# Token-major layout behind attention: 95 expert blocks in two chains, with pieces of the shared network between their stages

## The diff under test

Behind attention the residual `acc` now holds tokens on the partitions (8 tiles of 128 tokens x 2048 features). The output projection is made per token tile in four column panels, the first layernorm takes its statistics per token tile with bn_stats and normalises tile by tile, and x1 is transposed in fp32 by TensorE for the gate and for bf16 use. The routing builds three tables with one entry per row of each of 95 slots: the row of the expert's weights (out of bounds where the slot two before had the same expert), the token, and the place of the result. The sorted blocks are dealt to two chains, the first half to even slots and the second half to odd slots; each chain has one buffer for w1 and one for w2, filled by two gathers of 16 KB fp32 rows each. A slot gathers its rows from `xl`, transposes them, multiplies by w1 with the rows stationary, transposes the hidden block, multiplies by w2 and scatters an fp32 result to `yr`, which needs no zeros. The shared network is cut in 128 pieces of sixteen 512-column matmuls: 16 run ahead of the slots, one inside each slot in two halves, and 17 behind them. The tail loads the eight results of each token, sums them with their weights, and takes transposes, fc2, the second layernorm and the store per token tile. The zero fills, `xs`, `meta`, `yl` and the fixed block counts by rank are gone.

```diff
-def rank_cap(r):
-    return min(CAP, T * TOPK // (r + 1))
-def rank_blocks(r):
-    return -(-rank_cap(r) // 128)
-ORDER = [r for pair in zip(range(NE // 2), range(NE - 1, NE // 2 - 1, -1)) for r in pair]
-UNITS = [(q, w, min(4, rank_blocks(r) - 4 * w))
-         for q, r in enumerate(ORDER) for w in range(2) if rank_blocks(r) > 4 * w]
-NU = len(UNITS)
-FIRST = {q: min(u for u in range(NU) if UNITS[u][0] == q) for q in range(NE)}
-LAST = {q: max(u for u in range(NU) if UNITS[u][0] == q) for q in range(NE)}
...
+    r_A = [sb(f"r_A{i}", [128, 1024], BF16, RB + 22336 + 2048 * i) for i in range(2)]
+    r_B = [sb(f"r_B{i}", [128, 8 * 2 * NS], BF16, RB + 26432 + 3072 * i) for i in range(2)]
+    r_big = sb("r_big", [128, 1024], F32, RB)
+    assert RB + 26432 + 6144 <= AB + 79488
+    interb = sb("interb", [128, 4 * 1024], BF16, AB + 32768)
+    w1s = [sb(f"w1s{i}", [128, 8192], BF16, AB + 16384 * i) for i in range(2)]
+    w2s = [sb(f"w2s{i}", [128, 8192], BF16, AB + 46720 + 16384 * i) for i in range(2)]
+    hb = sb("hb", [128, 1024], BF16, AB + 40960)
...
+    def slot_chain(l):
+        return l % 2
+    def quanta(p):
+        s, r = p // 16, p % 16
+        if r < 8:
+            return [[], [("up", 4 * s + r // 2, r % 2)]]
+        pn, t0 = (r - 8) // 2, r % 2 * 4
+        return [[("dn", s, pn, t0), ("dn", s, pn, t0 + 1)],
+                [("dn", s, pn, t0 + 2), ("dn", s, pn, t0 + 3)]]
+    QUANTA = [q for p in range(NPIECE) for hf in range(2) for q in quanta(p)[hf]]
...
+        def piece(p, hf):
+            s, r, u = p // 16, p % 16, p // 2
+            rg = ring[u % NRING]
+            if r % 2 == 0 and hf == 0:
+                t.wait_ge(s_ring[u % NRING], 16 * (u // NRING + 1))
+            if r < 8:
+                key = ("up", 4 * s + r // 2, r % 2)
+                b = QBANK[key]
+                w0 = r % 2 * 512
+                if hf == 0:
+                    take(b, key)
+                for c in range(8 * hf, 8 * hf + 8):
+                    ins = t.matmul(pwin(b), rg[:, c * 128:(c + 1) * 128],
+                                   x1b[:, c * 1024 + w0:c * 1024 + w0 + 512],
+                                   start=(c == 0), stop=(c == DC - 1))
+                if hf == 1:
+                    ins.then_inc(full[b], 1)
+                return
+            for key in quanta(p)[hf]:
+                tt = key[3]
+                b = QBANK[key]
+                take(b, key)
+                if r == 8 and hf == 0 and tt == 0:
+                    for i in range(8):
+                        evicted(("up", 4 * s + i // 2, i % 2))
+                for c in range(4):
+                    ins = t.matmul(pwin(b), interb[:, c * 1024 + tt * 128:c * 1024 + tt * 128 + 128],
+                                   rg[:, c * 512:(c + 1) * 512],
+                                   start=(c == 0), stop=(c == 3))
+                ins.then_inc(full[b], 1)
...
+        for tt in range(NQT):
+            wo(3, tt)
+            if tt >= 2:
+                x1_transp(tt - 2)
+            if tt >= 3:
+                gate(tt - 3)
+            if tt >= 4:
+                logits(tt - 4)
...
+        for p in range(PIECES0):
+            piece(p, 0)
+            piece(p, 1)
+            if PIECES0 - 10 <= p < PIECES0 - 2:
+                table(p - (PIECES0 - 10))
+        def rows_in(l):
+            t.wait_ge(s_xst[l % NXS], 16 * (l // NXS + 1))
+            take("pT1", ("X", l))
+            for k in range(MC):
+                ins = t.transpose(PT["pT1"][:, k * 128:(k + 1) * 128],
+                                  xst[l % NXS][:, k * 128:(k + 1) * 128], ident[:, :])
+            ins.then_inc(full["pT1"], 1)
+        def m1(l):
+            c = slot_chain(l)
+            evicted(("X", l))
+            t.wait_ge(s_w1[c], 32 * (l // 2 + 1))
             for wi in range(2):
                 b = ["pA.0", "pA.1"][wi]
+                take(b, ("m1", l, wi))
...
+        def h_transp(l):
+            take("pT2", ("H", l))
+            evicted(("m1", l, 0))
+            evicted(("m1", l, 1))
+            for k in range(MC):
+                ins = t.transpose(PT["pT2"][:, k * 128:(k + 1) * 128],
+                                  hb[:, k * 128:(k + 1) * 128], ident[:, :])
+            ins.then_inc(full["pT2"], 1)
...
+        for l in range(NS):
+            m1(l)
+            if l + 1 < NS:
+                rows_in(l + 1)
+            piece(PIECES0 + l, 0)
+            h_transp(l)
+            piece(PIECES0 + l, 1)
+            m2(l)
+        for p in range(PIECES0 + NS, NPIECE):
+            piece(p, 0)
+            piece(p, 1)
...
+        def normalise(tt):
+            s.wait_ge(s_ln, 2 * tt + 2)
+            scale_of(tt, mv[:, 2 * tt + 1:2 * tt + 2], 1.0)
+            s.activation(acc[:, tt * 2048:(tt + 1) * 2048], acc[:, tt * 2048:(tt + 1) * 2048],
+                         AF.Identity, scale=rstd[:, tt:tt + 1], bias=nmr[:, tt:tt + 1]
+                         ).then_inc(s_x1, 1)
...
+        def m2_out(l):
+            if l >= 2:
+                s.wait_ge(s_ys[l % 2], 16 * (l // 2))
+            for wi in range(2):
+                b = produced(s, ("m2", l, wi))
+                s.activation(ysb[l % 2][:, wi * 512:wi * 512 + 512], pwin(b), AF.Copy
+                             ).then_inc(done[b], 1)
...
+        cmp = r_cmp[:, :].rearrange("p (l e) -> p l e", e=NE)
+        step(v.tensor_tensor(cmp, each(blk, NE), over(nb, NS), ALU.is_ge))
+        step(v.reduce_sum(ex_of, cmp, axis=AX.X))
+        step(v.tensor_tensor(scr[:, 2:NS], ex_of[:, 2:NS], ex_of[:, 0:NS - 2], ALU.is_equal))
+        step(v.memset(scr[:, 0:2], 0.0))
+        step(v.tensor_scalar(scr, scr, float(NOTOKEN), p0c, ALU.mult, ALU.add))
+        step(v.tensor_scalar(ex_of, ex_of, 128.0, -128.0, ALU.mult, ALU.add))
+        step(v.tensor_tensor(widx[:, :], ex_of, scr, ALU.add))
+        v.sem_inc(s_widx, 1)
+        floor_of(blk, 1.0 / NS, 0.5 / NS - 0.5)
+        floor_of(prev, 1.0 / NS, 0.5 / NS - 0.5)
+        step(v.tensor_tensor(scr, blk, prev, ALU.not_equal))
+        step(v.tensor_scalar(blk, blk, 1.0, None, ALU.add))
+        step(v.tensor_tensor(blk, blk, scr, ALU.mult))
+        step(v.tensor_scalar(blk, blk, -1.0, None, ALU.add))
+        step(v.tensor_scalar(first, first, 128.0, 1.0, ALU.mult, ALU.add))
+        step(v.tensor_tensor(te(val), te(pos), over(first, NQT), ALU.add))
         step(v.tensor_tensor(val, val, cho, ALU.mult))
...
+        def combine(tt):
+            v.wait_ge(s_yt[tt % 2], 128 * (tt // 2 + 1))
+            for k in range(TOPK):
+                w = cwk[:, 8 * tt + k:8 * tt + k + 1]
+                dst = ybf[tt % 2] if k == TOPK - 1 else ysum[tt % 2]
                 if k == 0:
+                    v.tensor_scalar(ysum[tt % 2][:, :], yt[tt % 2][0][:, :], w, None, ALU.mult
+                                    ).then_inc(s_sum, 1)
+                    continue
+                v.wait_ge(s_sum, 7 * tt + k)
+                if k == TOPK - 1 and tt >= 2:
+                    produced(v, ("yT", tt - 2))
+                v.scalar_tensor_tensor(dst[:, :], yt[tt % 2][k][:, :], w, ysum[tt % 2][:, :],
+                                       ALU.mult, ALU.add
+                                       ).then_inc(s_ybf if k == TOPK - 1 else s_sum, 1)
...
-            if h == 0:
-                g.wait_ge(s_const, 6)
-            u0, u1 = NU * h // NH, NU * (h + 1) // NH
-            b0, nb = BLOCK0[u0], BLOCK0[u1] - BLOCK0[u0]
-            g.dma_start(d_xs[b0 * 128:(b0 + nb) * 128].rearrange("(b p) l -> p b l", p=128),
-                        zero[:, :].unsqueeze(1).to_broadcast([128, nb, 1024])
-                        ).then_inc(s_zero, 16)
-        for i in range(NYL):
-            g.dma_start(d_yl[i].rearrange("(p b) (h l) -> p (b h) l", p=128, h=2),
-                        zero_f[:, :].unsqueeze(1).to_broadcast([128, 16, 512])
...
+        def load_w1(l):
+            c = slot_chain(l)
+            gather(w1s[c][:, 0:4096], d_w1[0], widx, l, last_w, s_w1[c])
+            gather(w1s[c][:, 4096:8192], d_w1[1], widx, l, last_w, s_w1[c])
+        def load_w2(l):
+            c = slot_chain(l)
+            for h in range(2):
+                gather(w2s[c][:, h * 4096:(h + 1) * 4096], d_w2[h], widx, l, last_w, s_w2[c])
+        def load_rows(l):
+            gather(xst[l % NXS][:, :], d_xl, tokidx, l, last_tok, s_xst[l % NXS])
+        def load_unit(u):
+            src = d_up[4 * (u // 8) + u % 8] if u % 8 < 4 else d_dn[4 * (u // 8) + u % 8 - 4]
+            g.dma_start(ring[u % NRING][:, :], src).then_inc(s_ring[u % NRING], 16)
+        def send(l):
+            for wi in range(2):
+                read_out(g, ("m2", l, wi))
             g.indirect_dma_start(
...
-        def add_y(u, b):
-            k = BLOCK0[u] + b
-            read_out(g, ("w2", u, b))
-            if k >= NYL:
-                g.wait_ge(s_ys[(k - NYL) % NYB], 16 * ((k - NYL) // NYB + 1))
-            g.indirect_dma_start(
-                out=d_yl[k % NYL],
```

(233 more changed lines are left out.)

1128 lines of the change are left out of this document (405 added, 723 removed).

## What the kernel has to compute

```python
def attn(x):                     # 16 heads of 128, latent k/v of 512
    q = x @ Wq;  kv = x @ Wkv;  k = kv @ Wk;  v = kv @ Wv
    mask = (ki <= qi) & ((qi - ki < 128) | (ki < 16))
    return softmax(where(mask, q @ k.T / sqrt(128), min)) @ v @ Wo

def ffn(x):                      # H 2048, LAT 1024, INTER 1024, 32 experts in 4 groups
    scores = sigmoid(x @ gate_w.T);  sb = scores + gate_bias
    # the 2 groups with the largest sum of their two best sb, then the 8 best experts in them
    cw = 2.5 * (scores of the 8 chosen, divided by their sum), 0 elsewhere
    x_lat = x @ fc1_w.T
    h = relu(einsum('tl,eil->eti', x_lat, w1)) ** 2 * cw.T[:, :, None]
    routed = einsum('eti,eli->tl', h, w2) @ fc2_w.T
    shared = relu(x @ shared_up_w.T) ** 2 @ shared_down_w.T     # inner width 4096
    return shared + routed

x = layernorm(x + attn(x));  x = layernorm(x + ffn(x))
```

## Where the time went without the edit

| what | value |
|---|---|
| median of three runs | 2784.46 us |
| profiled execution | 2791.59 us |
| span of its slowest core (core 1) | 2789.7 us |
| TensorE busy | 2333.6 us, 84% |
| VectorE busy | 910.8 us, 33% |
| ScalarE busy | 686.0 us, 25% |
| GpSimd busy | 842.7 us, 30% |
| moved by DMA | 385.04 MB, 138 GB/s on average |
| chain that ended last | TensorE 67%, DMA 16%, issue 5% |

### One profiled run, no edit

How to read it: one execution, slowest core, us unless ns; L and a number is a source line. 1 busy time by engine, 2 the same in 40 slices (tenths; PEclk the granted TensorE clock), 3 DMA queues, 4 the chain that set the end, 5 groups by cost and what they waited for, 6 DMA issues and landing times.

```text
span 2789.7 us, 35751 instructions; the slowest of 8 cores (2751.1 to 2789.7 us)
## 1 busy us (share of the span) xinstructions
PE 2333.6 (84%) x12688; PEld 1170.4 (42%) x12688; DVE 910.8 (33%) x1427; ACT 686.0 (25%) x1168; POOL 842.7 (30%) x762
## 2 busy tenths in 40 slices
PE   6899979659977777788989999999899999899491
PEld 2455534255433333233444444444454545444230
DVE  0344421451320101102333333333333434333347
ACT  0455510221202011020322232232233323232120
POOL 2111100130024454311334444334343444443003
PEclk9999979858998999899999999999999999999695
DMA  9986776000358676776579888899889999999703
GB/s 174 272 232 186 208 197 111 14 16 1 57 70 107 92 105 108 99 126 109 105 146 168 153 163 161 147 162 173 139 146 158 178 177 178 180 181 174 228 1 120
DMA packets 161031, 385.04 MB, mean 138 GB/s; under 512 B 48048, under 2 KB 51264, under 8 KB 160352
## 3 DMA queue, kind: packets, MB, share of 16 engines
q0 software_dynamic: 109040, 309.77, 64.6%
q1 hardware_dynamic: 51824, 73.00, 8.4%
HBM read 472.63 MB, written 165.38 MB: 229 GB/s over the span
## 4 chain that ended last, share of the span: by engine, by line
PE 67%; DMA 16%; issue 5%; ACT 4%; DVE 4%; another core or an unknown queue 2%; POOL 1%; SPq 0%; ACTq 0%; DVEq 0%; POOLq 0%
PE pA L601 16%; PE pB L618 10%; PE pC L618 9%; PE pA L556 6%; DMA dns<-dn 5%; PE pA L364 4%; DMA ups<-up 3%; PE pA L463 3%; PE pB L569 3%; DMA w2s<-w,widx 2%; PE pC L569 2%; PE pA L529 2%; ACT xT L777 2%; PE pB L515 2%
## 5 line engine op out<-in xcount | busy, mean ns | idle before, releaser
L601 PE MATMUL pA<-xT,w1s 128*128 128x512 bf16 (+23 forms) x3008 | 543.6, 339 | 33.6 <-ACT ub L788 29.3
L788 ACT ACTIVATE ub<-pA 128x512 f32<-128x512 f32 x376 | 223.8, 597 | 897.6 <-PE pA L601 776.4
L1243 POOL DMA_INDIRECT yl<-ysb,meta_i x162 | 264.7, 1634 | 563.7 <-DVE ysb L1072 411.2
L601 PEld LDWEIGHTS pA<-xT,w1s 128*128 128x128 bf16 x3008 | 279.4, 98 | 294.0 <-issue 57.6
L1063 DVE TENSOR_TENSOR hT<-ub 128x512 bf16<-128x512 f32 x376 | 258.7, 692 | 317.7 <-ACT ub L788 295.5
L618 PE MATMUL pB<-w2s,hT 128*128 128x512 bf16 x1296 | 296.9, 383 | 15.7 <-DMA w2s<-w,widx 14.1
L618 PE MATMUL pC<-w2s,hT 128*128 128x512 bf16 x1296 | 295.7, 382 | 2.7 <-DMA w2s<-w,widx 2.7
L556 PE MATMUL pA<-x1b,ups 128*128 128x512 bf16 x1024 | 236.4, 394 | 39.7 <-DMA ups<-up 39.7
L618 PEld LDWEIGHTS pB<-w2s,hT 128*128 128x128 bf16 x1296 | 126.2, 99 | 166.8 <-issue 22.0
L1175 POOL DMA_INDIRECT w1s<-w,widx x128 | 137.7, 1076 | 188.8 <-PE pA L601 142.2
L618 PEld LDWEIGHTS pC<-w2s,hT 128*128 128x128 bf16 x1296 | 126.3, 98 | 153.4 <-issue 6.6
(11 more groups left out here) (195 smaller groups left out, 2256.1 us busy)
## 6 DMA issues: line engine op xcount, KB each, us to landing
xst<-xs SPq DMA_DIRECT2D x30, 1024.0 KB
xs<-zero POOLq DMA_DIRECT2D x7, 2816.0 KB, 20.5
ups<-up POOLq DMA_DIRECT2D x32, 512.0 KB
dns<-dn POOLq DMA_DIRECT2D x64, 256.0 KB
yl<-zero POOLq DMA_DIRECT2D x3, 4096.0 KB, 40.3
yt<-yl SPq DMA_DIRECT2D x24, 512.0 KB, 14.7
xs<-zero POOLq DMA_DIRECT2D x5, 2304.0 KB, 12.1
xst<-xs SPq DMA_DIRECT2D x11, 768.0 KB
```

The lines of the kernel that those rows point to most:

```text
L601: ins = t.matmul(pwin(b)[:, 0:nc_u], w1s[sl][:, lc * 1024 + mi * 128:lc * 1024 + (mi + 1) * 128], xT[u % 2][:, lc * 512:lc * 512 + nc_u], ...
L788: s.activation(ub[mi % 2][:, :], pwin(b), AF.Relu).then_inc(done[b], 1)
L1243: g.indirect_dma_start(out=d_yl[k % NYL], out_offset=bass.IndirectOffsetOnAxis(ap=meta_i[:, 2 * k:2 * k + 1], axis=0), in_=ysb[k % NYB][:, ...
```

## Timing with the edit

The kernel now needs 16.0% less time.

The changed kernel takes 2355.34 us as the median of four runs (2318.51 to 2539.16), against 2780.24 us before, here the median of four runs. The ratio, taken over executions in which neither die was disturbed, is 0.8396, with a 95% interval of 0.8299 to 0.8492: some 445 us less. The time lies in the range of the prediction, 145 us above its centre of 2190 us by the ratio and 165 us by the median.

What follows compares the result with a forecast made beforehand. TensorE was taken to bound the slots, with DMA close behind. Attention 380, to the end of fc1 255, routing and first pieces 75, slots 1300, last pieces 60 and tail 125 sum to 2195 us; predicted 2190, range 2010 to 2420.

Steps and rivals of the forecast that it cites:

- TensorE with DMA close behind: Expert stage before the change: TensorE holds it, busy 827 of 900 us, with DMA 95% busy at 165 GB/s.
- the accumulating adds: Old return of expert results: listed among the removed parts with zero fills and scatters, with no time of their own.
- A slot of 12 us: Each slot's matmuls, transposes and piece take TensorE some 12 us, so 95 slots are 1140 us if it sets the pace.
- The waits for weights: In the slots, single buffers and frequent expert changes make loads bursty; TensorE waits for some, 1300 us against 1140.
- The average rate: DMA in the slots: 1050 us for expert and shared weights plus 160 for rows and results, 1210 us.
- The bare rate: Weight loads that cast run at half the copying queue's 312 GB/s, 156 GB/s.
- The routing gap and the last pieces: Routing and first pieces before the slots take 75 us; 17 pieces behind them at 3.7 us take 60 us.
- The end of fc1: Reached after 380 us of attention and 255 us more, with layernorm by tile saving about 70 us.
- The tail: After the last pieces: 125 us, set by 33.5 MB of results at about 14 us per token tile.
- One core for all: Whole kernel: one sum of stages, 2195 us, with no term for differences between cores.
- The way to a slower kernel: Each expert's w1 and w2 loads lie bare between slots, 33 times 27 us on 1140, about 2930 us; slower: 0.02.

## Afterwards

### Why the prediction was right in its range, and where it missed

**The main cause.** Three things carry the gain of about 445 us: fewer row blocks, results that are written and not added, and the layernorms and the tail made per token tile. Putting the shared network under the transfers of the expert weights brings nothing on top by itself. It makes up for what the new slots of one block with one buffer cost.

Two intermediate kernels show it. The kernel before with only its block count cut from 162 to 95 took 2583 us (ratio 0.9273), 202 us less. With its indirect DMA then writing the results where it had added them, it took 2459 us (0.8885), another 108 us less; a token's results overwrite each other there, and their sum is left out, which the changed kernel takes in its tail. The changed kernel (0.8396) is a further 136 us below that. By stretch, in us, each from the trace of one core:

| stretch | before, core 1 | 95 blocks, core 6 | and plain writes, core 7 | changed, core 5 |
|---|---|---|---|---|
| attention | 387 | 372 | 371 | 361 |
| projection to the end of fc1 | 316 | 315 | 316 | 213 |
| shared network and experts | 1897 | 1695 | 1569 | 1579 |
| tail | 189 | 195 | 194 | 128 |
| sum | 2789 | 2577 | 2450 | 2281 |

The third row from the two intermediate kernels (95 blocks with adds, then with plain writes):

```profile
687.00:2382.00 1695.00, 1231.60 (x6321) 608.25 (x6392) 398.16 (x445) 320.46 (x480) 609.01 (x574) 0.87 0.89 146
687.00:2256.00 1569.00, 1230.52 (x6387) 606.31 (x6383) 397.22 (x445) 320.48 (x480) 543.15 (x574) 0.90 0.88 157
```

In the old order, one stage behind the other, with the same 95 blocks and with plain writes, the two stages take 1569 us; in the new order they take 1579. The last step of 169 us between these two cores lies in the first layernorm (103), the tail (66) and attention (10), less the 10 of the third row, and the slowest core shows 136 of it.

Measured from the changed kernel, each part looks larger. With the shared pieces moved behind the slots it took 2652 us (0.9507), 309 us more, and more than the kernel before with 95 blocks: the bare slots took 1313 us, with TensorE waiting 267 us for weights and 180 us between the two matmul stages of a slot. With the matmul work of 67 blocks put back it took 2577 us (0.9235), 233 us more. So the new slots need the pieces, but the pair of them is no faster than the old stages. No run put pieces of the shared network between the old units of up to four blocks.

**The other parts of the gain.** The first layernorm per token tile, between the column panels of the projection, brought 103 us: 316 us from projection to the end of fc1 became 213, and TensorE is busy in all of them, at a granted clock of 0.99 against 0.81. The projection starts at 361 us, 26 earlier. With its zero fills shrunk by the cut to 95 blocks the kernel before starts it at 372 us, and with fills of 33.5 MB put back the changed kernel starts it 4 us later; the rest wasn't followed. The tail per token tile brought 61 us. Both are read from the traces; no run took either alone. Zero fills and accumulating adds put back into the changed kernel cost its slots 59 us on core 5 (1435 against 1376).

**TensorE with DMA close behind: right.** The forecast read the expert stage before as held by TensorE with DMA almost as tight. With only the block count cut to 95, 436 us of TensorE work came off and 182 us of the stage (1286 to 1104 us), as DMA was then busy all the time. The forecast named the accumulating adds among what goes and gave them no price; they were worth 108 us at 95 blocks.

**A slot of 12 us: close.** The forecast was 95 slots of 12 us, 1140 us, if TensorE sets the pace. With every load of expert weights but the first of each chain left out, the slots took 1083 us on cores 0 to 3, 11.4 each.

**The waits for weights: the mis-sized term.** The forecast put 160 us on top of TensorE's time, for loads that come in bursts into one buffer per chain. The mechanism was right. The size was 293 us: 1376 us with the loads (core 5), 1083 without them (core 0, another chip). The waits that the trace names on core 5 are 235 us:

```profile
PE pA L603 <- DMA w1s<-w,widx: 156.4, 33, 12.3
PE pB L625 <- DMA w2s<-w,widx: 78.3, 29, 5.4
```

There are 62 waits of up to 12 us, about one per load of a matrix. The other 60 us or so are slower matmuls: TensorE is busy 1141 us of the slots at a granted clock of 0.93 with the loads, and 1069 us at 1.00 without them. Two places on core 5 show where the clock goes, the same sixteen matmuls behind a short wait and behind a long one (start, duration, idle before):

```profile
1800.06 3.61 PE L603 MATMUL pA<-w1s,xT 128*128 128x512 bf16 x16 [4.01 <-DMA w1s<-w,widx]
1866.86 5.01 PE L603 MATMUL pA<-w1s,xT 128*128 128x512 bf16 x16 [12.27 <-DMA w1s<-w,widx]
```

A chain changes expert about every third slot, and its next w1 can't be asked for before the old one was read, two slots ahead of its use. The average rate didn't bind: DMA was busy 78% of the slots, 1073 us, where the forecast had 1210. What was read too kindly is that a load must arrive in two slots whatever the average. No run gave a chain a second buffer, so that part is argued. The bare rate was better than assumed. Taking the expert loads out removed 130 MB and 728 us of queue time (59.7% of 2281 us less 32.0% of 1980 us), which is 178 GB/s of bf16 against the 156 assumed, or, as an estimate with twice the bytes on the reading side, about 357 GB/s of fp32 read. The Trainium skill, "DMA: Bandwidth & Descriptors", section "Measured (HBM→SBUF, 128 partitions, SWDGE, issued from GpSimd)", states that with both cores of an HBM domain streaming each gets roughly half of its bandwidth, about 358 GB/s. The estimate from these queue times agrees.

**The routing gap and the last pieces: too short.** From the end of fc1 to the first slot 120 us passed (75 forecast), and the last 17 pieces took 83 us (60 forecast). Each holds a 0.5 MB unit of shared weights that was asked for right after 4 MB of others and took nearly 30 us to land; TensorE stood still for 20 us of the first and 16 us of the second. Between fc1 and the slots TensorE also waited 17 us for VectorE's adds and 9 us for the first rows. The chain that ended last on core 5, first between the stages, then behind the slots (start, duration):

```profile
585.63 28.74 DMA ring<-up
614.62 6.47 PE pC L509 x16
```

```profile
2044.39 17.81 DMA w2s<-w,widx
2062.45 3.61 PE pB L625 x16
...
2070.29 29.68 DMA ring<-up
2100.22 16.45 PE pC L509 x64
```

And what GpSimd had issued just ahead of the second (start, duration, idle before):

```profile
2068.49 1.17 POOL L1318 DMA_DIRECT2D fc2w<-fc  x2
2070.29 0.53 POOL L1265 DMA_DIRECT2D ring<-up  x1 [0.63 <-PE pC L523]
```

The two halves of fc2 went first, though the first fc2 matmul comes some 95 us later. No run changed the order of these loads, so what another order would save is not shown. The end of fc1 at 574 us, against 635 forecast, just about paid for both. The terms close: 2195 less 61 at fc1, plus 45 before the slots, 76 in them, 23 behind them and 3 in the tail are the 2281 us of core 5.

**The tail: right.** 125 us forecast, 128 measured, and set by the loads of the eight results per token in turn with their sums: on the chain of the last 221 us, which takes in the last pieces, VectorE's sums hold 22% and these loads 17%.

**One core for all: the step left out.** The sum was that of a typical core: 2195 us forecast, 2281 measured on core 5. The time is the slowest core's. In three further executions of the changed kernel cores 1 and 3 take 2299 to 2346 us while the other six stay within 2234 to 2280. In the profile of the kernel before all eight lie within 2751 to 2790. That is some 40 to 65 us of the miss.

The traces show what the slow cores wait for. In the profiled execution of the changed kernel TensorE waits 227 us for VectorE on core 1 (152 of them for the copy of the transposed hidden block) and 59 us for weights; on core 5 it is 235 us for weights and nothing for that copy. The same form shows with the matmul work of 67 blocks put back: there cores 0 to 3 took 2460 to 2489 us and cores 4 to 7 took 2523 to 2574. TensorE's waits on core 5 of that run have a line that core 0 lacks:

```profile
PE pB L628 <- DVE hT L1161: 40.6, 23, 3.5
```

and VectorE's own waits there name no releaser inside the core:

```profile
DVE hT L1161 <- remote: 58.2, 19, 5.4
```

Without the expert loads it was largest: cores 5 and 7 took 2230 and 2220 us in the profile, with 124 and 118 us of TensorE's waits for that copy, and cores 0 to 3, without such waits, 1971 to 1983. VectorE starts a short copy some us after TensorE's transposes are done, and TensorE waits behind it. In each of these traces it happens on the cores of one die only, and there most on the odd ones. What delays VectorE is open, and it wasn't shown that this accounts for all of the slowest core's extra time.

**The way to a slower kernel** was that every load lies bare between the slots, 33 times 27 us. The loads cost 293 us and not 890: each named wait is of at most 12 us, so most of each transfer ran under matmuls.

### What to carry to other kernels

Before cutting work on the engine that bounds a stage, read how busy the next resource is in that stage: with DMA at 90%, 436 us less of matmuls gave 182. Price a part from both ends. Taken out of the changed kernel, the overlap of shared network and weights was worth 309 us; against the old order with the same blocks and the same plain writes the new order brought nothing (1579 against 1569 us), because its slots of one block need the overlap to cover their own waits. Judge single-buffered loads by the time from the last read of the buffer to its next use, not by the average rate, and try issuing small loads that are needed at once ahead of large ones that are needed later, which no run here did.

### What was not expected of the hardware

An indirect DMA that adds into HBM cost more than one that writes, with the same bytes: the stage that it kept on DMA ran at 170 instead of 190 GB/s and took 1104 instead of 986 us.

Gathers whose rows are nearly all out of bounds cost little: with the expert loads left out all 380 are still issued, and TensorE is busy 1069 of 1083 us on core 0. The page's HBM reads were the same 1004.58 MB with and without the expert loads, though the queue moved 258.74 or 128.78 MB. Bytes of gathers with left-out rows are read from the queue's row, not from that line.
